# Two heads inside the lag in the convolution strips, and a later place for the transposes of down factor A

**Profile.** One profiled execution on the slowest core, in us unless ns is written; L12 is line 12 of the kernel. 1 busy time (PEld: TensorE's weight loads), 2 busy tenths in 40 slices (PEclk: granted clock), 3 DMA queues, 4 the chain that ended last, 5 costly groups with the idle time before them and its releaser, 6 DMA issues.

```text
span 185.1 us, 3416 instructions; the slowest of 8 cores (177.9 to 185.1 us)
## 1 busy us (share of the span) xinstructions
PE 142.7 (77%) x1449; PEld 103.1 (56%) x1449; DVE 104.9 (57%) x192; ACT 67.4 (36%) x101; POOL 28.5 (15%) x33
## 2 busy tenths in 40 slices
PE   0000193694999998869955999679999999999994
PEld 0000192593999997825525565424445864554893
DVE  3898989867886798390667304572758410020400
ACT  3258282915193430450566131751574400010000
POOL 2797644600000000004800000000000000000000
PEclk9999999669699999978996699979999999999999
DMA  4999957579999999997897404163010000000230
GB/s 73 188 313 373 292 181 214 110 149 210 208 226 277 197 203 207 219 213 228 262 307 282 113 0 115 18 212 113 3 54 4 0 4 0 0 0 0 78 124 28
DMA packets 7502, 26.83 MB, mean 145 GB/s; under 512 B 1336, under 2 KB 1984, under 8 KB 6720
## 3 DMA queue, kind: packets, MB, share of 16 engines
q1 hardware_dynamic: 6160, 20.25, 45.5%
q0 software_dynamic: 1184, 6.32, 9.8%
q10 hardware_dynamic: 144, 0.05, 0.2%
HBM read 21.97 MB, written 1.13 MB: 125 GB/s over the span
## 4 chain that ended last, share of the span: by engine, by line
PE 64%; DVE 15%; DMA 9%; ACT 5%; issue 5%; SPq 1%; DVEq 0%; ACTq 0%
PE ps L953 22%; PE ps L1082 15%; PE ps L968 9%; PE ps L936 7%; DMA early<-kd 5%; PE ps L1052 3%; PE ps L1071 3%; DMA kd<-khl 2%; ACT wgu L769 2%; DMA ints_sb<-ints 2%; PE ps L984 2%; DVE chain L447 2%; DVE bp L546 2%; DVE bp L545 2%; PE ps L1090 1%
## 5 line engine op out<-in xcount | busy, mean ns | idle before, releaser
L953 PE MATMUL ps<-xs,wgu 128*128 128x512 f16 (+1 forms) x192 | 47.6, 407 | 2.5 <-DVE ad_hl L699 2.5
L953 PEld LDWEIGHTS ps<-xs,wgu 128*128 128x128 f16 (+1 forms) x192 | 19.9, 107 | 25.6 <-issue 5.5
L1082 PE MATMUL ps<-early,wd 128*128 128x512 f16 (+3 forms) x165 | 29.6, 336 | 0.0
L903 PE MATMUL ps<-bp 128*16 128x32 f32 x64 | 3.7, 230 | 26.8 <-DVE bp L551 26.8
L1082 PEld LDWEIGHTS ps<-early,wd 128*128 128x128 f16 (+1 forms) x165 | 15.9, 98 | 11.4
L598 DVE SCALAR_TENSOR_TENSOR wgu<-wraw,wgu 128x1024 f16<-128x1024 f32 (+1 forms) x11 | 13.2, 1199 | 11.6 <-ACT wgu L769 11.6
L968 PE MATMUL ps<-xs,wgu 128*128 128x128 f16 x288 | 17.1, 219 | 3.0 <-issue 3.0
L903 PEld LDWEIGHTS ps<-bp 128*16 128x16 f32 x64 | 3.1, 121 | 27.1 <-DVE bp L551 27.1
L968 PEld LDWEIGHTS ps<-xs,wgu 128*128 128x128 f16 x288 | 16.3, 98 | 3.3 <-issue 3.3
L769 ACT ACTIVATE wgu<-wraw 128x1024 f16<-128x1024 f32 (+1 forms) x11 | 11.3, 1026 | 16.3 <-PE ps L953 10.0
L936 PE MATMUL ps<-early 128*128 128x128 f16 (+1 forms) x192 | 13.6, 242 | 3.1 <-DMA early<-kd 3.1
(11 more groups left out here) (131 smaller groups left out, 211.6 us busy)
## 6 DMA issues: line engine op xcount, KB each, us to landing
wraw<-wall SPq DMA_DIRECT2D x15, 512.0 KB, 5.5
early<-kd SPq DMA_DIRECT2D x6, 576.0 KB, 8.4
bp<-stage SPq DMA_DIRECT2D x20, 172.0 KB, 10.0
ad_hl<-kd SPq DMA_DIRECT2D x2, 576.0 KB, 11.9
stage<-xr SPq DMA_DIRECT2D x4, 256.0 KB, 6.8
x<-xa SPq DMA_DIRECT2D x4, 256.0 KB, 12.8
y<-xs SPq DMA_DIRECT2D x3, 256.0 KB, 2.3
wraw<-wall SPq DMA_DIRECT2D x1, 384.0 KB, 3.4
```

The costliest lines, as they stand in the source:

```text
L903: mm(ps[0:CA, K_BANK[i], h:HG * CC:HG], g1[i][:, h, :], fac2[i][:, h, :], start=(h == 0), stop=False, skip_group_check=True)
L953: last = mm(o, wgu[:, m % NGU, we, c:c + f], xs_k[xe][:, :, k], start=(k == 0 and we == 0 and xe == 0), stop=False)
L1082: mm(ps[:, bank or DOWN_BANK[k], cols], wd[0:kf, we, w], act[0:kf, m, ae, cols], start=(m == 0 and we == 0 and ae == 0), stop=False)
```

**Starting point.**

| what | before |
|---|---|
| time, median of 3 runs | 186.5 us (185.78 to 186.82) |
| the profiled execution, its own time | 186.88 us |
| its span (slowest core) | 185.1 us |
| spans of the eight cores | 177.9 to 185.1 us |
| TensorE busy | 142.7 us, 77% |
| VectorE busy | 104.9 us, 57% |
| ScalarE busy | 67.4 us, 36% |
| convolution matmuls (L936), mean of one weight load | 162 ns |
| early gate/up matmuls (L968, weights at unit step), mean of one weight load | 98 ns |
| strip loads (`early<-kd`), 576 KB each, median from issue to landing | 8.4 us |
| DMA packets of the whole kernel | 7502, of them 782 of 8 KB or more |

**Reference program.**

```
# convolution: K[h, l] = 2 Re sum_n Ct[h, n] exp(dtA[h, n] l)
y = irfft(rfft(u, 2L) * rfft(K, 2L))[..., :L] + u * D[:, None]
x = x + y * (arange(L) < length[:, None])
# feed-forward, F = 1376, rank 16, one adapter per batch row
gate = x @ W_gate.T + 0.5 * (x @ A_gate[i].T) @ B_gate[i].T
up   = x @ W_up.T   + 0.5 * (x @ A_up[i].T)   @ B_up[i].T
act  = silu(gate) * up
x = x + act @ W_down.T + 0.5 * (act @ A_down[i].T) @ B_down[i].T
```

**Patch.** In `kd` and in the strips, eight heads stood inside each lag (`n h`); now four blocks of two heads stand one behind the other, each with two heads inside the lag (`h n`, `HI = 2`, `HO = 4`). A strip's partition is read as four pieces of 2304 bytes in place of one of 9216, a store writes pieces of 128 bytes in place of 512, and the step between weights in a convolution matmul is two elements in place of eight. The mask has one copy per position and batch row; it is made early, and the masking multiplication is two instructions that broadcast it over the heads. The three rounds of transposes of down factor A stand ahead of tiles 7, 8 and 9 in place of 5, 6 and 7, and in their tiles the splits of the factor come ahead of the weight splits.

```diff
+HI = 2
+HO = HG // HI
...
-AD_BEFORE = (5, 6, 7)
+AD_BEFORE = (7, 8, 9)
...
-        kd = nc.dram_tensor("kd", [NHG * 2, KZ * HG], F16, kind="Internal").ap()
+        kd = nc.dram_tensor("kd", [NHG * 2 * HO, KZ * HI], F16, kind="Internal").ap()
...
-        mask = sb("mask", [P, 2, KL, HQ, NB], F32)
+        mask = sb("mask", [P, KL, NB], F32)
...
         def kernel_store(eng, i):
-            dst = bass.AP(kd.tensor, (i * 2 * KZ + P - 1) * HG, [[CC * HG, CA], [KZ * HG, 2], [1, CC * HG]])
-            eng.dma_start(dst, khl[:, i].rearrange("a e c h -> a e (c h)")).then_inc(s_kw[i], 16)
+            dst = bass.AP(kd.tensor, (i * 2 * HO * KZ + P - 1) * HI, [[CC * HI, CA], [KZ * HI, 2 * HO], [1, CC * HI]])
+            eng.dma_start(dst, khl[:, i].rearrange("a e h c -> a (e h) c")).then_inc(s_kw[i], 16)
 
         def strip_load(eng, g, e):
 
-            src = bass.AP(kd.tensor, (g * 2 + e) * KZ * HG, [[HG, CHUNK], [1, STRIP * HG]])
-            eng.dma_start(strips[g][e * CHUNK:(e + 1) * CHUNK].rearrange("p n h -> p (n h)"),
-                          src).then_inc(s_strip[g], 16)
+            src = bass.AP(kd.tensor, (g * 2 + e) * KZ * HG, [[HI, CHUNK], [KZ * HI, HO], [1, STRIP * HI]])
+            eng.dma_start(strips[g][e * CHUNK:(e + 1) * CHUNK], src).then_inc(s_strip[g], 16)
...
             def conv_add(g):
...
-                v.tensor_tensor(ym, ym, flat_mask, ALU.mult).then_inc(s_ym, 1)
+                for j in range(2):
+                    last = v.tensor_tensor(ym_j[:, j], ym_j[:, j], mask_h, ALU.mult)
+                last.then_inc(s_ym, 1)
...
-            for j in range(2):
-                op(f"mask{j}", tt(mask[:, j], lenf[:].unsqueeze(1).unsqueeze(1).to_broadcast([P, KL, HQ, NB]),
-                                  lpos.rearrange("p (k b) -> p k b", k=KL).unsqueeze(2).to_broadcast([P, KL, HQ, NB]),
-                                  ALU.is_gt))
-            after("mask1")
...
# VectorE, in the loop over the tiles (ScalarE is changed in the same way)
+                if m in AD_BEFORE:
+                    for i in range(2):
+                        ad_low(2 * AD_BEFORE.index(m) + i)
                 for _ in SPLIT_AT[m]:
                     w_low(done)
                     done += 1
-                if m in AD_BEFORE:
-                    for i in range(2):
-                        ad_low(2 * AD_BEFORE.index(m) + i)
...
# TensorE, convolution
-                        t = strips[g][:, CHUNK * (o + 1):CHUNK * (o + 1) + P, hh]
+                        t = strips[g][:, hh // HI].rearrange("p (n i) -> p n i", i=HI)[:, CHUNK * (o + 1):CHUNK * (o + 1) + P, hh % HI]
```

More of the change, by code:

```diff
@@ L143, in build @@
         zrow = sb("zrow", [P, P], F16)
-        khl = sb("khl", [CA, NHG, 2, CC, HG], F16)
+        khl = sb("khl", [CA, NHG, 2, HO, CC * HI], F16)
         warm = sb("warm", [NH, 2], F32)
@@ L153, in build @@
         xr_h, xr_l = xr_hl[:, 0], xr_hl[:, 1]
-        strips2 = early[:, 2 * XR:2 * XR + 2 * HG * STRIP].rearrange("p (s n h) -> p s n h", s=2, h=HG)
+        strips2 = early[:, 2 * XR:2 * XR + 2 * HG * STRIP].rearrange("p (s h n) -> p s h n", s=2, h=HO)
         strips_late = ad_hl[:].rearrange("p m q e b r -> p (m q e b r)")[:, 0:HG * STRIP]
-        strips = [strips2[:, 0], strips2[:, 1], strips_late.rearrange("p (n h) -> p n h", h=HG), strips2[:, 0]]
+        strips = [strips2[:, 0], strips2[:, 1], strips_late.rearrange("p (h n) -> p h n", h=HO), strips2[:, 0]]
         act = early[:, 0:2 * FT * TOK].rearrange("p (m e n) -> p m e n", m=FT, e=2)
@@ L160, in build @@
         sg = early[:, o1:o1 + 4 * TOK].bitcast(F32).rearrange("p (s n) -> p s n", s=2)
-        kd_zeros = tf[0:2 * NHG].rearrange("p q n -> p (q n)").bitcast(F16)[:, 0:(P - 1) * HG]
+        kd_zeros = tf[0:2 * NHG * HO].rearrange("p q n -> p (q n)").bitcast(F16)[:, 0:(P - 1) * HI]
         xr_raw = stage[0:CHUNK, 0:2 * XR].bitcast(F32)
@@ L302, in a_part, with pair_lags @@
             return a_hl[:, e, 2 * half:2 * half + 2, 2 * i:2 * i + 2].rearrange("p k q g b r -> p k (q g b r)")
+        def pair_lags(i, ho):
+            return ps[0:CA, K_BANK[i], ho * CC * HI:(ho + 1) * CC * HI].rearrange("a (c i) -> a c i", i=HI)
         def late_pair(blk, jq):
@@ L391, in _ @@
                 ("c11", lambda: ts(term(c4, 1, 1), term(c4, 0, 0), -1.0, None, ALU.mult)),
+                ("mask", lambda: tt(mask[:], lenf[:].unsqueeze(1).to_broadcast([P, KL, NB]),
+                                    lpos.rearrange("p (k b) -> p k b", k=KL), ALU.is_gt)),
             ]
-            needs = {"c11": "c00"}
+            needs = {"c11": "c00", "mask": "lenf"}
             def fill():
@@ L554, in kernel_low @@
                 dve.wait_ge(s_kh, i + 1)
-                hi, lo = [khl[:, i, e].rearrange("a c h -> a (c h)") for e in range(2)]
+                hi, lo = [khl[:, i, e].rearrange("a h c -> a (h c)") for e in range(2)]
                 v.scalar_tensor_tensor(lo, ps[0:CA, K_BANK[i], 0:HG * CC], S_K, hi, ALU.mult,
@@ L622, in conv_add @@
                 ym = tf[:].rearrange("p q n -> p (q n)")
-                flat_mask = mask[:].rearrange("p j k h b -> p (j k h b)")
+                ym_j = ym.rearrange("p (j k h b) -> p j k h b", j=2, k=KL, h=HQ)
+                mask_h = mask[:].unsqueeze(2).to_broadcast([P, KL, HQ, NB])
                 dve.wait_ge(s_y, g + 1)
@@ L784, in kernel_high @@
                 act_e.wait_ge(s_k, i + 1)
-                s.activation(khl[:, i, 0].rearrange("a c h -> a (c h)"), ps[0:CA, K_BANK[i], 0:HG * CC], ACT.Copy,
+                s.activation(khl[:, i, 0].rearrange("a h c -> a (h c)"), ps[0:CA, K_BANK[i], 0:HG * CC], ACT.Copy,
                              scale=S_K).then_inc(s_kh, 1)
@@ L878, in _ @@
                 s.activation(act[rows, m, 0], af[rows, m % 2], ACT.Copy).then_inc(s_acth, 1)
-                for _ in SPLIT_AT[m]:
-                    w_high(done)
-                    done += 1
                 if m in AD_BEFORE:
@@ L886, in _ @@
                         s.activation(ad_part(0, part), turned_ad(part), ACT.Copy, scale=S_W).then_inc(s_adh, 1)
+                for _ in SPLIT_AT[m]:
+                    w_high(done)
+                    done += 1
                 if m == 8:
@@ L902, in kernel_sum @@
                 for h in range(HG):
-                    mm(ps[0:CA, K_BANK[i], h:HG * CC:HG], g1[i][:, h, :], fac2[i][:, h, :],
+                    mm(pair_lags(i, h // HI)[:, :, h % HI], g1[i][:, h, :], fac2[i][:, h, :],
                        start=(h == 0), stop=False, skip_group_check=True)
-                mm(ps[0:CA, K_BANK[i], 0:HG], onehot, d_row[:, i * HG:(i + 1) * HG],
+                mm(ps[0:CA, K_BANK[i], 0:HG * CC].rearrange("a (h n) -> a h n", h=HO)[:, :, 0:HI], onehot, d_row[:, i * HG:(i + 1) * HG],
                    start=False, stop=True, skip_group_check=True).then_inc(s_k, 1)
@@ L1140, in _ @@
             sp.wait_ge(s_zero, 2)
-            sp.dma_start(kd[:, 0:(P - 1) * HG], kd_zeros).then_inc(s_kz, 16)
+            sp.dma_start(kd[:, 0:(P - 1) * HI], kd_zeros).then_inc(s_kz, 16)
             w_load(0)
```

**Outcome.** Change in run time: -3.3%.

The changed kernel takes 180.26 us (178.69 to 180.84, median of 4 executions) against 186.14 us before: ratio 0.9669, 95% interval 0.9596 to 0.9743. That is 5.9 us faster, where 10.3 us were forecast, and 0.3 us above the upper end of the forecast range of 173.5 to 180 us. Some executions of every kernel are a few per cent longer, with a lower granted clock on some of the cores; times and ratios leave them out.

What follows compares the result with a forecast made beforehand. Limits: busy DMA engines and strip landing from about 38 to 82 us, then TensorE waiting for VectorE and ScalarE from 88 to 121 us. 186.5 - 11.8 + 1.3 = 176.0, stated as 176.2 us, range 173.5 to 180.

Steps and rivals of the forecast that it cites:

- a wait of 4.4 us ahead of tile 5: Feed-forward: transposes of down factor A wait 4.4 us for tile 3's gated product; moving them later saves this.
- 2.5 us ahead of tile 7: Feed-forward: tile 7 waits 2.5 us for the factor's low parts, needed only from tile 9 on after the change.
- 4.9 us that transposes and two tiles lost at the low clock: Feed-forward: low-clock losses of 1.9 us in 16 transposes, 1.1 in tile 5 and 1.9 in tile 7 are saved.
- The wait of 1 to 1.5 us expected ahead of the down products: Down products: the last low parts come behind tile 8's long VectorE work, a new wait of 1 to 1.5 us.
- the new strip layout would come out even: Convolution and strips: some 0.8 us saved by weight loads; perhaps 0.8 us lost to 128-byte stores and four times the packets.
- the forecast's own way to a slower kernel: Strips: packets' fixed cost doubles landing, adding 8.5 us to group 1 and 4 us later; about 188 us; chance of slower 0.04.
- my 0.3 us for each of four groups: Convolution: weight loads at a step of two instead of eight save about 0.3 us per group.
- the 0.8 us of the sum: Convolution: the total saving from quicker weight loads over all groups, some 0.8 us.

**Why the prediction was right on the transposes and wrong on the strips.**

The main cause of the gain is the later place of the transposes of down factor A, together with the order of the splits that goes with it. Made alone, it took the kernel to 176.9 us, ratio 0.945, which is 10.3 us less. The forecast counted a wait of 4.4 us ahead of tile 5, 2.5 us ahead of tile 7, and 4.9 us that transposes and two tiles lost at the low clock, 11.8 us in all. The low clock is in the trace before: 0.50 was granted in the transposes behind the first wait, 0.83 in tile 5 and 0.76 in tile 7. From tile 3's start to the end the slowest core went from 104.6 to 92.8 us in the changed kernel, 11.8 us less. Both waits went, the granted clock was 1.00 there, and each full round of transposes took 1.87 us and each tile from tile 5 on 5.18 to 5.20 us.

The wait of 1 to 1.5 us expected ahead of the down products did not come: the forecast had that step wrong by the whole term. With the transposes moved alone, the down products followed tile 10 without a gap (136.20 plus 0.71 us, then 136.90). That the whole was still 10.3 us and not 11.8 goes with other rows of the traces. The forecast read the core with the most to win. Of the kernel before, core 3 waited 2.4 us ahead of the transposes and cores 1 and 2 waited 3.5, and the mean from tile 3 to the end fell by 10.1 us. And with the transposes moved alone, cores 1 and 3 still waited 1.1 us there, and the slowest core 2.2 us for a load of low-rank factors. So it was partly luck that the size came out at 10.3 us: a wait that didn't come made up for a saving counted too high.

The step that failed was that the new strip layout would come out even: 0.8 us saved by quicker weight loads against 0.8 us for packets and small stores. The layout alone made the kernel slower, ratio 1.029, 5.4 us. In the changed kernel it took back 4 us of the 10.3: 0.967 against 0.945. The direction was that of the forecast's own way to a slower kernel, but not its size: from the issue of group 1's strip loads to their use it took 10.2 us in place of 8.7 (means over eight cores), where that way had the landing doubled.

Both sizes in that step were wrong.

- A cost lay in the stores. With the later transposes, load packets of 9216 bytes and two stores a group, pieces of 128 bytes in place of 512 moved the start of group 1's convolution from 45.5 to 47.3 us, the issue of the last group's strip loads from 48.1 to 52.2 us, and tile 3 from 79.5 to 82.7 us (means over eight cores). The ratio went from 0.9555 to 0.9744, on two chips; the two intervals overlap by a little. This agrees with the Trainium skill, "DMA: Bandwidth & Descriptors", Specifications, which gives 512 bytes as the least transfer for full rate and says that below it the engine does a read-modify-write; the traces show the delay and not what the engine does inside.
- The cost did not lie in the number of load packets alone. Strip loads in 2304-byte packets with 512-byte stores took 176.7 us, ratio 0.943, as good as large packets.
- The two are tied. A store of 16 KB issued at 39 us shares the DMA engines with strip loads. Beside load packets of 9216 or 9972 bytes the small stores let the last strip loads go out only at 52.2 and 52.9 us; beside 2304-byte packets, at 48.5 us, though the pieces were as small. The small load packets of the changed kernel thus spare it most of the delay of its last store: with the transposes moved alone those loads went out at 47.8 us. This fits the Trainium skill, "DMA: Bandwidth & Descriptors", Queues, rings and completion order, which states that a DMA engine takes turns between queues at packet granularity. If its packets are those that the profile counts, which no run here shows, each turn that the store waits is as long as one packet of the loads.
- The quicker convolution was worth more than I said and brought less. A group's 64 matmuls took 3.0 us in place of 4.0 (mean of group 2, and 2.6 us where nothing interrupted them), 1 us and not 0.3; my 0.3 us for each of four groups also was not the 0.8 us of the sum. But it only came sooner to the next wait: on the slowest core the waits for strips rose from 3.1 to 7.2 us.
- A part that the forecast did not have at all is the late blocks of instructions: waits without a releaser, each of which ends 1.3 to 1.8 us after a 16 KB packet of the DMA queue "instruction". They are told by this timing and not by a run of their own. Between 36 us and tile 3 TensorE waited for them 1.3 us a core before, 2.1 us with the transposes moved alone, 3.2 us when the small stores were added to that, and 4.5 us in the changed kernel (means over eight cores); on the slowest core it went from 3.0 to 8.2 us, more than the 4.1 us by which its waits for strips grew.

A theory tried on the way, that the packets' number lengthens the full stretch of the queues, had a true premise and a false end. The queue time per DMA engine rose from 82.5 to 84.8 us with small load packets alone, and the kernel was no slower. Busy time of the queues was not what TensorE waited for; it waited for strips and for instructions that came late.

What stays open: how much of the layout's loss in the changed kernel is due to its small stores, since their cost was measured beside large load packets only, and how much to late instructions; how the first part is shared between the stores of group 1 and of the last group; why the blocks of instructions come later; and whether the masking in two instructions has a part. None of these was tried apart.

**What to carry to other kernels.**

When a layout trades inner run length for something else, look at both ends of it: the 16 KB store that feeds two loads of 576 KB can set the time, since all that follows waits for its landing. Price a small store by where it is issued: in pieces of 512 bytes, with the transposes moved alone, it took 3.9 us to land when issued at 32.5 us, and the loads that waited for it went out 8.7 us after its issue when that was at 39.4 us, among the strip loads. In pieces of 128 bytes issued at 39 us it took 10.1 us beside load packets of 2304 bytes and 14.5 us beside those of 9972. So its length from issue to landing says more than its bytes. And when transposes or splits stand in an in-order queue ahead of work that is ready, move them to where their input has long been there; the wait, the clock after it, and the tile behind it come back together (11.8 us on the slowest core here for 6.9 us of waits). And when waits without a releaser stand at the same matmul on several cores, compare them with the packets of the queue "instruction": here each ended just behind one.

**What the runs showed of the hardware.**

- Weight loads of a 128x128 float16 block took 98 ns at a step of two elements, 118 ns at four and 162 ns at eight (16 bytes). Neither of the last two is free. The Trainium skill, "SBUF — State Buffer", under "Door 1: The DMA port swizzle", gives lines of 16 bytes with at least two hits per line for full bandwidth and puts the free step at 8 elements of bf16. Eight elements are one hit per line and cost 65% more, so the second figure doesn't hold here. Four elements are two hits per line and still cost 20% more, so the first rule comes nearer and isn't exact either; the measurement decides.
- TensorE stood still at fixed places of its program, 126 matmuls apart, until 1.3 to 1.8 us after a 16 KB packet of the queue "instruction" had ended (181 waits in ten traces). One such place is behind the 49th matmul of the last group, where the changed kernel's cores 1, 3 and 7 stood for 0.9 us; between 36 us and tile 3 these waits rose from 1.3 to 4.5 us a core. The Trainium skill, "Runtime: NRT & Kernel Launch", Instruction fetch mechanics, says that instructions come in blocks over a DMA queue of their own. The traces agree as far as they go, with 16 KB packets on such a queue; no run changed these blocks or their timing.
- More packets for the same bytes raised the queues' busy time (2.3 us per engine for 1536 more packets and 24 more loads) without raising the kernel's time.
